# Slot tables stored pick by pick: the layout of a bf16 moving operand of TensorE

**Profiler page.** The page is one execution under the profiler, slowest core; times in us unless marked ns, Lnnn a source line. Parts: engine busy times, 40 slices in busy tenths (PEclk is TensorE's granted clock), DMA queues, the critical chain, the costliest instruction groups (busy, mean ns, idle before and its releaser), DMA issues.

```text
span 2376.8 us, 50764 instructions
## 1 busy us (share of the span) xinstructions
PE 2121.1 (89%) x11974; PEld 1685.4 (71%) x11975; DVE 1228.3 (52%) x2165; ACT 1154.7 (49%) x2830; POOL 1366.4 (57%) x1380
## 2 busy tenths in 40 slices
PE   2999887889988888888989996689999999999997
PEld 1666555766666666666666674348999999999997
DVE  8998996555655655565655667442222222222221
ACT  3564335666666666666666665822322233222332
POOL 3424774777777777777777773014444544444443
PEclk9999888999999999999999999859999999999999
DMA  4000005333333333333333342647666666666663
GB/s 153 1 9 20 5 4 160 104 106 104 105 105 105 106 104 106 104 106 104 106 104 103 104 123 83 223 152 210 181 186 181 177 180 181 187 180 177 179 181 76
DMA packets 135355, 290.30 MB, mean 122 GB/s; under 512 B 28452, under 2 KB 76768, under 8 KB 135171
## 3 DMA queue, kind: packets, MB, share of 16 engines
q0 software_dynamic: 68736, 140.65, 23.6%
q1 hardware_dynamic: 66563, 149.00, 19.2%
HBM read 253.61 MB, written 34.37 MB: 121 GB/s over the span
## 4 chain that ended last, share of the span: by engine, by line
PE 54%; DVEq 12%; DVE 11%; issue 11%; POOL 9%; DMA 2%; ACT 0%; POOLq 0%; SPq 0%; ACTq 0%
PE B L1502 16%; PE B L1606 16%; PE B L1615 15%; POOL edge_rows L503 5%; DVE ACC L562 5%; POOL BIG L516 4%; DVEq L899 4%; DVEq L891 2%; DVEq L731 2%; PE B L1475 2%; PE B L1575 2%; DVE W2A L562 1%; DVE BIG L562 1%; DVEq L898 1%; PE B L1594 1%
## 5 line engine op out<-in xcount | busy, mean ns | idle before, releaser
L516 POOL DMA_INDIRECT BIG<-table,W2A x848 | 801.7, 945 | 279.1 <-issue 226.6
L562 DVE TENSOR_TENSOR ACC<-ACC,B 128x512 f32 x848 | 582.9, 687 | 397.2 <-PE B L1502 290.9
L1171 ACT ACTIVATE BIG<-B,SMALL 128x128 f32<-128x128 f32 (+1 forms) x889 | 250.4, 387 | 531.4 <-PE B L1606 531.4
L1502 PE MATMUL B<-BIG,W2A 128*128 128x256 f32 x1696 | 418.2, 390 | 74.9 <-DVE ACC L562 60.0
L1502 PE MATMUL B<-BIG 128*128 128x256 f32 x1696 | 415.7, 389 | 36.9 <-DVE ACC L562 19.2
L1502 PEld LDWEIGHTS B<-BIG,W2A 128*128 128x128 f32 x1696 | 290.6, 189 | 178.8 <-issue 153.1
L1502 PEld LDWEIGHTS B<-BIG 128*128 128x128 f32 x1696 | 298.6, 190 | 145.8 <-issue 105.1
L1606 PEld LDWEIGHTS B<-BIG,W1A 128*128 128x128 f32 x3360 | 393.4, 193 | 10.1 <-DVE BIG L565 2.6
L1606 PE MATMUL B<-BIG,W1A 128*128 128x128 f32 x3360 | 394.3, 276 | 3.8 <-DVE BIG L565 3.8
L1615 PE MATMUL B<-W2A,BIG 128*128 x1680 | 381.9, 381 | 1.8 <-issue 1.1
L536 POOL DMA_INDIRECT out_dram<-BIG,SMALL x105 | 170.5, 1623 | 342.4 <-DVE BIG L565 324.7
(11 more groups left out here) (250 smaller groups left out, 1949.5 us busy)
## 6 DMA issues: line engine op xcount, KB each, us to landing
W1A<-in_w SPq DMA_DIRECT2D x105, 1024.0 KB
BIG<-table,W2A POOLq DMA_INDIRECT x848
W2A<-in_w SPq DMA_DIRECT2D x1, 8192.0 KB, 27.7
token_x<-BIG SPq DMA_DIRECT2D x24, 256.0 KB, 2.1
out_dram<-ACC SPq DMA_DIRECT2D x1, 6144.0 KB
W2A<-in_x SPq DMA_DIRECT2D x1, 3584.0 KB, 13.4
table<-ACC SPq DMA_DIRECT2D x2, 1792.0 KB, 9.9
W2A<-in_x SPq DMA_DIRECT2D x1, 2560.0 KB
```

Source lines behind the costliest of these rows:

```text
L516: pool.indirect_dma_start(G[h][:, u, :], None, table, bass.IndirectOffsetOnAxis(ap=dst_T[:, c:c + 1], axis=0)).then_inc(gath[h][u // 2], 16)
L562: return dve.tensor_tensor(o, a, b, op)
L1171: return nc.scalar.activation(o, i, fn, **kw)
L1502: last = mm(B[u][:, k * D:(k + 1) * D], OH[h % 2][:, u, k * P:(k + 1) * P], G[h][:, u, :], start=True, stop=True)
```

**Old kernel.**

| | before |
|---|---|
| time of the profiled kernel, median of 3 runs | 2380.01 us |
| span of the profiled execution | 2376.8 us |
| TensorE busy over the span | 2121.1 us (89%) |
| VectorE, ScalarE, GpSimd busy | 1228.3, 1154.7, 1366.4 us |
| the 98 products of the slot tables | from 1548.39 us, 37.40 us |
| granted TensorE clock, 1548 to 1590 us | 0.50 of full speed |
| granted TensorE clock, 1590 to 1596 and 1596 to 1600 us | 0.50 and 0.82 |
| first product of the first expert tile | 1593.37 us |

**Reference program.**

```
logits = xt @ Wr + br
probs = jax.nn.softmax(logits, axis=-1)
top_p, top_idx = jax.lax.top_k(probs, TOP_K)
weights = top_p / top_p.sum(axis=-1, keepdims=True)
...
h = jax.nn.gelu(jnp.einsum('end,edh->enh', xe, W1) + b1[:, None, :], approximate=False)
y = jnp.einsum('enh,ehd->end', h, W2) + b2[:, None, :]
...
sel = jnp.take_along_axis(y_tok, top_idx[:, :, None], axis=1)
out = (weights[:, :, None] * sel).sum(axis=1)
```

**Patch.** The axes of `pc_tokens` are swapped in memory, from (210 rows, 14 picks) to (14 picks, 210 rows). TensorE reads the 210 elements of a pick next to each other, where they lay 14 elements apart. VectorE and ScalarE write through a rearranged view in the old order of axes, so that neighbouring elements of their output lie 210 elements apart. `pc_at` and `pc_tile` stay as they are.

```diff
-        pc_tokens = [grid(W1A, R0 + 8 * NE + 1472 * s, 2 * ST, PC, BF16) for s in range(2)]
+        pc_tokens = [grid(W1A, R0 + 8 * NE + 1472 * s, PC, 2 * ST, BF16) for s in range(2)]
+        pc_by_slot = [a.rearrange("p c n -> p n c") for a in pc_tokens]
...
-                tt(pc_tokens[s][:, 0:ST, :], pc_tile[s], cols(pick_col, ST), ALU.mult)
+                tt(pc_by_slot[s][:, 0:ST, :], pc_tile[s], cols(pick_col, ST), ALU.mult)
...
-                cp(pc_tokens[g % 2][:, ST:2 * ST, :], pc_tile[g % 2], scale=row_1).then_inc(pc_rows, 1)
+                cp(pc_by_slot[g % 2][:, ST:2 * ST, :], pc_tile[g % 2], scale=row_1).then_inc(pc_rows, 1)
...
-                    last = mm(B[5][:, 0:2 * ST], pc_at[g % 2][:, :, c], pc_tokens[g % 2][:, :, c], start=False, stop=False)
+                    last = mm(B[5][:, 0:2 * ST], pc_at[g % 2][:, :, c], pc_tokens[g % 2][:, c, :], start=False, stop=False)
```

**After the run.** New time over old: 1.0096, so slower.

The kernel became slower: 2403.49 us (2400.45 to 2404.14, 4 runs) against 2380.64 us before (4 runs), a ratio of 1.0096 with a 95% interval of 1.0082 to 1.0111, or 22.85 us more. New lines push the numbers of the helpers up by one: L562 is now L563, L1171 is L1172 and L1575 is L1576.

A forecast was written before the change was run, and what follows sets the result against it. TensorE's 37.40 us bound the stretch; VectorE would take over: 1548.4 + 6 x 3.7 = 1570.6 us, plus 2.6 us gives 1573.2 instead of 1585.8 us. About 12.3 us off the end gave 2367.7 us, range 2363.5 to 2373.5 us.

The forecast's parts named there:

- TensorE's gain: In the 98 products: contiguous columns cut product spacing from 0.382 to 0.17 us, fourteen products from 5.3 to 2.4 us.
- The bound passes to VectorE: In the seven groups: comparisons 1.93 us plus strided write 1.5 us instead of 0.92 us, with gaps 3.7 us a group.
- The counter-case: ScalarE's strided 2-byte writes at four cycles an element: 6.1 us a group, kernel about 2386 us; slower by over 0.2%: 0.02.
- The clock and all that follows: After the sum: everything waits on it, so about 12.3 us come off the end; clock stays 0.50 until the experts begin.

**Why the prediction was wrong.**

**The main cause.** The kernel became 22.85 us slower because VectorE and ScalarE now write 2-byte elements 420 bytes apart, and their writes take 6.47 and 6.60 us for each group of 1470 elements instead of 0.92 and 1.52 us. That made the two comparisons and the write on VectorE, 8.63 us a group over seven groups, the bound of a stage that TensorE had bounded at 5.3 us. With the same table and TensorE's same contiguous reads, but both engines walking in memory order, so that they write contiguously and read strided, the kernel took 2375.08 us instead of 2403.49 us. VectorE alone is enough for the loss: with ScalarE's write left contiguous the kernel took 2403.92 us.

**TensorE's gain: right.** The prediction compared a product with strided columns, 560 ns, with one of the same 210 columns read contiguously, 350 ns, and forecast 0.17 us from one product to the next instead of 0.382 us. It measured 0.174 us, and 2.64 us for fourteen.

**The bound passes to VectorE: right that it passes, wrong in the cost of the write, and this is the step that failed.** The prediction took a strided write to cost VectorE only its lead over one element a cycle: 1.5 us instead of 0.92 us, a group period of 3.7 us, and nothing on ScalarE. That 1.5 us was ScalarE's time for a contiguous write, and no row of the kernel before showed a scattered 2-byte write. The write measured 6.47 us, 4.4 ns an element, and the period, which was to fall from 5.3 to 3.7 us, rose to 8.63 us; that turned a forecast saving of 12.3 us (the prediction's own end times, 1585.8 and 1573.2 us, lie 12.6 us apart) into a loss of 22.85 us. No run had a write of 1.5 us in every group, so what such a write would have saved is not shown. The prediction also read ScalarE's 1.52 us for 1470 elements as one element per 0.96 GHz cycle. The rows give only the ratio, 0.97 elements per ns, start-up of the instruction included: in the kernel before, ScalarE took 0.38 us for 256 and 0.57 us for 512 elements a partition out of PSUM, 0.75 ns for each more.

**The counter-case: named, its write priced nearly right, its kernel time not, and given almost no chance.** It was "strided 2-byte writes cost ScalarE several cycles an element", at four cycles 6.1 us a group and 2386 us. ScalarE measured 6.60 us. The kernel's time, 2403.49 us, was still far above the 2386 us, because the counter-case let only ScalarE slow down. VectorE slows as much, and it has the two comparisons, 1.93 us, in series with its write: 8.63 us a group and not 6.1 us. The warning sign was in the same rows: TensorE's read with a step of 28 bytes already cost 2.2 times the contiguous one, and the prediction did not ask whether a step would cost the two writers as much.

**Does ScalarE hold VectorE up? No.** With ScalarE writing contiguously (1.52 us) and VectorE alone strided, at 210 bytes, VectorE's write took 6.61 us and the kernel 2403.92 us; with both strided at 210 bytes, in the one group measured, it took 6.63 us. The reverse was not run: whether ScalarE's 6.60 us would be as long beside a VectorE that writes contiguously stays open. The loss does not hang on it.

**The clock and all that follows: right.** The granted clock stayed at 0.50 during the stage, and the rest of the kernel moved as a block: the stage from the opening to the closing product grew by 22.2 us, the median time by 22.85 us, and what follows the closing product took 791.1 us before and 790.9 us after.

**Open.** Why a 2-byte write into a new stretch costs 4.4 ns where a 4-byte one costs 1.9 ns (2.81 us/1470) is not shown: the runs give the two prices, not their reason.

**What to carry to other kernels.**

A layout moves a stride from the reader to the writer; price both ends before trading, and by the width of the element. Here a 2-byte read with a step of 28 bytes cost 1.8 to 2.0 ns an element on TensorE, VectorE and ScalarE alike, and a 2-byte write with a step of 30 bytes or more 4.4 to 4.7 ns. If a transposed table must be made, let the engine write contiguously and read with the step (2.8 us against 6.5 us here), or write 4-byte elements (2.7 to 3.1 us at 20 bytes and more, in twice the memory) and let TensorE read every other 2-byte half. A middle way is a table in blocks of three rows: TensorE's fourteen products took 2.63 us from it, and VectorE's write 2.86 us, measured in one group.

**What the runs showed of the hardware.**

- Scattered writes to SBUF cost by the share that enters a new stretch of 16 bytes (a size inferred from the times below), and beyond 16 bytes the distance hardly matters. 1470 2-byte elements took VectorE 0.93, 2.86, 4.33, 5.87 and 6.45 us at 2, 6, 10, 14 and 30 bytes; 4-byte elements took 1.69, 2.26 and 2.81 us at 4, 12 and 20 bytes. The Trainium skill, page "Advanced Engine Details and Errata", section "SBUF Cachelines", states 16-byte lines with a penalty when each access goes to a different one. The runs agree: 6.45 to 6.73 us for every step of 30 bytes and more against 0.93 us contiguous. The Trainium skill, page "SBUF — State Buffer", section "Door 1: The DMA port swizzle", adds that up to 8 bf16 or 4 fp32 elements of stride come free. For writes the measurement decides otherwise: at a stride of 3 elements ScalarE took 2.97 us instead of 1.52 us in bf16, and 2.39 us instead of 1.52 us in fp32.
- TensorE read its 210 columns at full pace with a step of 4 bytes (the last group of the table of 4-byte elements): fourteen products in 2.64 us, as from the contiguous 2-byte table. From three 2-byte elements at a time, in blocks that start 84 bytes apart, it took 2.63 us; with a step of 28 bytes throughout, 5.49 us.
- VectorE's write of 0.92 us became 1.69 us when only its output was 4 bytes wide, contiguous as before. The Trainium skill, page "Advanced Engine Details and Errata", section "2x-1p Requirements", names 16-bit input and output and a unit step as conditions of two elements a cycle. The rows agree: 1470 elements in 0.92 us with 2-byte output, 1.69 us with 4-byte output.
